# Feed-forward weights and inputs split into halves for the layer-0 feed-forward part and the layer-1 experts

## The diff under test

The feed-forward part of layer 0 makes 64 of its 72 products by halves; the eight of the first two tiles at n = 0 stay f32. ScalarE writes the upper copies of x, of each weight tile and of each product h; VectorE subtracts for the lower ones. The products of up_e in the experts are made by halves too, so that ScalarE and VectorE each treat 128x512 of rows and 128x512 of weights for every expert, where they shared one 128x512 copy of the rows between them before. Thirteen more experts' weights are loaded after the output projection of layer 1's attention, and the other fifteen later, into tiles that come free. The first head's weights of layer 1 are loaded after the last gate_up, the output weights' codes and scales after the last down, and GpSimd multiplies these after the weights of head 1 instead of before those of head 0's lower half. The views that stand for fp32r are split into several tensors.

```diff
+AHEAD = 13
+LATE = {1: 27, 3: 28, 5: 29, 7: 17, 8: 18, 10: 19, 11: 20, 13: 21, 14: 22, 16: 23, 17: 24, 19: 25, 20: 26, 22: 30, 24: 31}
...
+        if e < WRING:
+            return sg(f"moe_w{e}"), 16
+        if e < WRING + AHEAD:
+            return at("moe_ahead", 16 * AHEAD)
+        return sg(f"moe_w{LATE_NTH[e] % WRING}"), 16 * (LATE_NTH[e] // WRING + 2)
...
-            sp.wait_ge(sg("a0_gT"), H)
-            load1(0)
             sp.wait_ge(sg("attn_out"), 2 * KC)
             sp.dma_start(wmod[1], a["wmod1"]).then_inc(again("in_wmod1")[0], 16)
+            sp.wait_ge(sg("f_u"), 2 * MT)
+            load1(0)
+            sp.wait_ge(sg("f_down"), 2 * KC)
             sp.dma_start(wo_c, a["wo_codes"]).then_inc(sg("in_wo"), 16)
...
+            sp.wait_ge(sg("attn_out"), 4 * KC)
+            for e in range(WRING, WRING + AHEAD):
+                sp.dma_start(we_of(e), a["w_moe"][e]).then_inc(sg("moe_ahead"), 16)
...
-                    if e + WRING < E:
-                        sp.wait_ge(*at("moe_down", e + 1))
-                        sp.dma_start(we[e % WRING], a["w_moe"][e + WRING]).then_inc(sg(f"moe_w{e % WRING}"), 16)
+                    if e in LATE:
+                        late, r = LATE[e], LATE_NTH[LATE[e]] % WRING
+                        sp.wait_ge(*at("moe_down", before(late) + 1))
+                        sp.wait_ge(sg(f"moe_w{r}"), 16 * (LATE_NTH[late] // WRING + 1))
+                        sp.dma_start(we_of(late), a["w_moe"][late]).then_inc(sg(f"moe_w{r}"), 16)
...
+                full = n == 0 and m in in_full
+                if s >= 2 and s != 3:
                     pe.wait_ge(sg("f_h"), s - 1)
+                if not full:
+                    pe.wait_ge(*at("f_x_lo", KC * (n + 1)))
+                    pe.wait_ge(*at("f_w_lo", f_w_hi_at(m)))
                 for up in range(2):
                     if s == 3:
                         pe.wait_ge(sg("y"), KC + up + 1)
                     for k in range(KC):
-                        i = nc.tensor.matmul(ffn_bank(n, m, up)[0:r, :], lut_w[:, up * UPC + k * INTER + m * P:up * UPC + k * INTER + m * P + r],
-                                             half(h_t, k, n), start=(k == 0), stop=(k == KC - 1))
+                        w = slice(up * UPC + k * INTER + m * P, up * UPC + k * INTER + m * P + r)
+                        if full:
+                            i = nc.tensor.matmul(ffn_bank(n, m, up)[0:r, :], lut_w[:, w], half(h_t, k, n),
+                                                 start=(k == 0), stop=(k == KC - 1))
+                        else:
+                            i = by_halves(ffn_bank(n, m, up)[0:r, :], wg_h[:, w], lut_w_r[:, w], part(xf[n][0], k), part(xf[n][1], k),
+                                          k == 0, k == KC - 1)
                     i.then_inc(sg(("f_g", "f_u")[up]), 1)
...
             def down(n):
+                pe.wait_ge(*at("f_w_lo", MT - len(in_full) + 2))
                 for m in range(MT):
                     r = min(P, INTER - m * P)
-                    pe.wait_ge(sg("f_h"), n * MT + m + 1)
+                    pe.wait_ge(*at("f_h_lo", n * MT + m + 1))
                     for o in range(KC):
-                        i = nc.tensor.matmul(bank(6 + o), lut_w[0:r, 2 * UPC + m * D + o * P:2 * UPC + m * D + o * P + P],
-                                             hsb[0:r, m * 512:m * 512 + 512], start=(m == 0), stop=(m == MT - 1))
+                        c = slice(m * D + o * P, m * D + o * P + P)
+                        i = by_halves(bank(6 + o), wd_h[0:r, c], wd_l[0:r, c], hsb_h[m][0:r, :], hsb_l[0:r, m * 512:m * 512 + 512],
+                                      m == 0, m == MT - 1)
...
             def up_e(e):
-                pe.wait_ge(*at(f"moe_w{e % WRING}", 16 * (e // WRING + 1)))
-                pe.wait_ge(*at(f"moe_xT_{e % 2}", e // 2 + 1))
+                pe.wait_ge(*at("moe_w_lo", e + 1))
+                pe.wait_ge(*at("moe_x_lo", e + 1))
                 if e >= 2:
                     pe.wait_ge(*at("moe_act", e - 1))
                 for j in range(2):
                     for k in range(KC):
-                        i = nc.tensor.matmul(bank(2 + 2 * (e % 2) + j)[:, 0:CAP],
-                                             we[e % WRING][:, k * D + j * P:k * D + j * P + P],
-                                             xT[e % 2][:, k * CAP:(k + 1) * CAP], start=(k == 0), stop=(k == KC - 1))
+                        w, c = slice(k * D + j * P, k * D + j * P + P), slice(k * CAP, (k + 1) * CAP)
+                        i = by_halves(bank(2 + 2 * (e % 2) + j)[:, 0:CAP], w_h[e % 2][:, w], w_l[e % 2][:, w],
+                                      x_h[e % 2][:, c], x_l[e % 2][:, c], k == 0, k == KC - 1)
...
-            for c in range(7, 11):
-                lut_act(c)
+            lut_act(7)
+            lut_act(8)
+            lut_act(9)
+
+            def upper_x(n):
+                for k in range(KC):
+                    act.wait_ge(*norm(("n1a", "n1b")[n], "out", k))
+                    nc.scalar.activation(part(xf[n][0], k), half(h_t, k, n), ACT.Copy).then_inc(sg("f_x_hi"), 1)
+
+            def upper_gate_up(m):
+                act.wait_ge(sg("lut_done"), -(-2 * UPC // LC))
+                act.wait_ge(sg("a0_sq_rows"), 16 * H)
+                nc.scalar.activation(up_tile(wg_h, m), up_tile(lut_w, m), ACT.Copy).then_inc(sg("f_w_hi"), 1)
+
+            def upper_down():
+                act.wait_ge(sg("lut_done"), LCH)
+                act.wait_ge(sg("attn_out"), 2 * KC)
+                for j in range(2):
+                    nc.scalar.activation(down_part(wd_h, j), down_part(lut_w[:, 2 * UPC:LUTC], j), ACT.Copy).then_inc(sg("f_w_hi"), 1)
+
+            def upper_h(n, m):
+                r = min(P, INTER - m * P)
+                act.wait_ge(sg("f_h"), n * MT + m + 1)
+                nc.scalar.activation(hsb_h[m][0:r, :], hsb[0:r, m * 512:m * 512 + 512], ACT.Copy).then_inc(sg("f_h_hi"), 1)
+
+            upper_x(0)
+            lut_act(10)
...
+            upper_gate_up(2)
+            upper_gate_up(3)
             silu_f(0, 0)
             lut_act(11)
+            upper_gate_up(4)
             silu_f(0, 1)
+            upper_h(0, 0)
+            upper_gate_up(5)
+            silu_f(0, 2)
+            upper_h(0, 1)
             lut_act(12)
-            silu_f(0, 2)
             part_square_act(act, "n1b", fc, fsq)
-            for m in range(3, MT):
-                silu_f(0, m)
-            for m in range(0, 3):
-                silu_f(1, m)
+            silu_f(0, 3)
+            upper_h(0, 2)
+            silu_f(0, 4)
+            upper_h(0, 3)
+            upper_down()
+            silu_f(0, 5)
+            upper_h(0, 4)
+            upper_h(0, 5)
+            upper_gate_up(0)
+            upper_gate_up(1)
+            upper_x(1)
+            silu_f(1, 0)
+            silu_f(1, 1)
+            upper_h(1, 0)
+            silu_f(1, 2)
+            upper_h(1, 1)
             part_square_act(act, "n2a", gc, gsq)
             for m in range(3, MT):
                 silu_f(1, m)
+                upper_h(1, m - 1)
+            upper_h(1, MT - 1)
...
-                nc.scalar.activation(xT[0], bank(0), ACT.Copy).then_inc(sg("moe_xT_0"), 1)
+                nc.scalar.activation(x_h[e % 2], bank(e % 2), ACT.Copy).then_inc(sg("moe_x_hi"), 1)
+
+            def weights_e(e):
+                act.wait_ge(*weights_in(e))
+                if e >= 2:
+                    act.wait_ge(*at("moe_up_1", e - 1))
+                nc.scalar.activation(w_h[e % 2], we_of(e)[:, 0:2 * D], ACT.Copy).then_inc(sg("moe_w_hi"), 1)
...
+            weights_e(0)
+            weights_e(1)
             rows_e(0)
+            rows_e(1)
             silu_e(0)
             for e in range(E):
-                if e % 2 == 0 and e + 2 < E:
+                if e + 2 < E:
                     rows_e(e + 2)
+                    weights_e(e + 2)
...
+            def lower_x(n):
+                for k in range(KC):
+                    dve.wait_ge(*at("f_x_hi", KC * n + k + 1))
+                    nc.vector.tensor_tensor(part(xf[n][1], k), half(h_t, k, n), part(xf[n][0], k).bitcast(F32), ALU.subtract)\
+                        .then_inc(sg("f_x_lo"), 1)
+
+            def lower_gate_up(m):
+                dve.wait_ge(*at("f_w_hi", f_w_hi_at(m)))
+                if m in in_full:
+                    dve.wait_ge(sg("f_u"), m + 1)
+                nc.vector.tensor_tensor(up_tile(lut_w_r, m), up_tile(lut_w, m), up_tile(wg_h, m).bitcast(F32), ALU.subtract)\
+                    .then_inc(sg("f_w_lo"), 1)
+
+            def lower_down():
+                for j in range(2):
+                    dve.wait_ge(*at("f_w_hi", MT - len(in_full) + j + 1))
+                    nc.vector.tensor_tensor(down_part(wd_l, j), down_part(lut_w[:, 2 * UPC:LUTC], j), down_part(wd_h, j).bitcast(F32),
+                                            ALU.subtract).then_inc(sg("f_w_lo"), 1)
+
+            def lower_h(n, m):
```

(125 more changed lines are left out.)

## The program it belongs to

```python
# layer 0, feed-forward: weights are looked up in a table of 16 values
w = lut[idx]                                  # gate, up: (688, 256); down: (256, 688)
h = silu(x @ gate.T) * (x @ up.T)
y = h @ down.T
# layer 1, attention: 16 heads of 128, weights = codes * scales
# layer 1, feed-forward: 32 experts, 4 chosen for each token, at most 256 tokens for an expert
gu = einsum('ech,ehf->ecf', buf, w13)         # (32, 256, 256) x (32, 256, 256)
g, u = split(gu, 2, axis=-1)
eo = einsum('eci,eih->ech', silu(g) * u, w2)  # (32, 256, 128) x (32, 128, 256)
routed = zeros_like(x).at[tok].add(out_slots * flat_w)
```

## The kernel as it stood

| | |
|---|---|
| median of 3 runs | 1074.91 us (1073.42 to 1075.51) |
| profiled execution | 1075.46 us, span 1073.6 us, mean granted clock 0.966 |
| TensorE matmul | 1007.0 us busy, 94% of the span |
| TensorE weight load | 798.8 us, 74% |
| VectorE | 741.8 us, 69% |
| ScalarE | 557.6 us, 52% |
| GpSimd | 285.2 us, 27% |
| chain that ended last | TensorE 77%, VectorE 11%, ScalarE 3%, DMA 3%, POOL 2% |

### Profiler output for the unedited kernel

The page is one execution under the profiler, slowest core; times in us unless marked ns, Lnnn a source line. Parts: engine busy times, 40 slices in busy tenths (PEclk is TensorE's granted clock), DMA queues, the critical chain, the costliest instruction groups (busy, mean ns, idle before and its releaser), DMA issues.

```text
span 1073.6 us, 16888 instructions
## 1 busy us (share of the span) xinstructions
PE 1007.0 (94%) x5736; PEld 798.8 (74%) x5736; DVE 741.8 (69%) x1303; ACT 557.6 (52%) x1105; POOL 285.2 (27%) x246
## 2 busy tenths in 40 slices
PE   7989999999999999999979999999996998579996
PEld 5779988988898854454459899898986454368885
DVE  5789998999899859942367878777785144625334
ACT  2567778878887787721145655555563032222321
POOL 1033244324433411030022121212200005536661
PEclk8999999999999999989989999999998999879997
DMA  7097777867876950340011111111000102268856
GB/s 229 4 237 165 169 169 156 187 148 162 167 160 164 255 117 10 144 102 0 1 60 30 59 42 46 59 29 59 29 0 14 61 1 78 82 206 275 272 180 205
DMA packets 82478, 121.56 MB, mean 113 GB/s; under 512 B 26100, under 2 KB 59647, under 8 KB 81793
## 3 DMA queue, kind: packets, MB, share of 16 engines
q1 hardware_dynamic: 70368, 86.88, 26.9%
q0 software_dynamic: 12032, 34.11, 16.1%
q10 hardware_dynamic: 32, 0.00, 0.0%
HBM read 70.28 MB, written 38.04 MB: 101 GB/s over the span
## 4 chain that ended last, share of the span: by engine, by line
PE 77%; DVE 11%; ACT 3%; issue 3%; DMA 3%; POOL 2%; POOLq 0%; ACTq 0%; SPq 0%; DVEq 0%
PE psum L656 9%; PE psum L658 9%; PE psum L657 9%; PE psum L882 5%; PE psum L1069 5%; PE psum L1026 5%; PE psum L710 5%; PE psum L907 3%; PE psum L829 3%; PE psum L699 3%; PE psum L788 3%; PE psum L769 3%; PE psum L1079 2%; PE psum L838 2%; DVE arena L1534 2%
## 5 line engine op out<-in xcount | busy, mean ns | idle before, releaser
L1534 DVE SCALAR_TENSOR_TENSOR arena<-arena,par_in 128x1024 f32<-128x1024 f32 x144 | 183.4, 1283 | 32.5 <-ACT arena L1153 22.9
L656 PE MATMUL psum<-G_r,arena_r 128*128 128x512 f32 x320 | 132.8, 415 | 4.6 <-DVE G_r L1627 4.1
L657 PE MATMUL psum<-G_r,arena_r 128*128 128x512 f32 x320 | 127.8, 399 | 0.0
L658 PE MATMUL psum<-G_r,arena_r 128*128 128x512 f32 x320 | 127.7, 399 | 0.0
L1986 POOL DMA_DIRECT2D arena<-arena x64 | 53.8, 983 | 207.4 <-DVE arena L1546 207.2
L1301 ACT ACTIVATE arena<-psum,small 128x256 f32<-128x256 f32 x128 | 59.4, 474 | 87.3 <-DVE small L1692 87.3
L1143 ACT ACTIVATE arena<-psum 128x1024 f32<-128x1024 f32 x48 | 49.3, 1027 | 62.0 <-PE psum L658 61.5
L656 PE MATMUL psum<-arena_r 128*128 128x256 f32 x256 | 77.9, 304 | 2.2 <-DVE arena_r L1717 1.5
L2002 POOL TENSOR_TENSOR arena_r<-arena,arena_r 128x512 fp32r<-128x512 f32 x16 | 20.7, 1294 | 214.7 <-ACT arena_r L1270 214.7
L656 PEld LDWEIGHTS psum<-G_r,arena_r 128*128 128x128 f32 x320 | 61.4, 192 | 18.7 <-DVE G_r L1627 4.9
L2035 POOL DMA_INDIRECT out_rows<-arena x64 | 62.7, 979 | 47.3 <-DVE arena L1880 25.0
(11 more groups left out here) (239 smaller groups left out, 2355.9 us busy)
## 6 DMA issues: line engine op xcount, KB each, us to landing
arena<-arena POOLq DMA_DIRECT2D x64, 256.0 KB, 5.7
arena<-in_w_moe SPq DMA_DIRECT2D x33, 384.0 KB, 4.2
slot_rows<-nowhere SPq DMA_DIRECT2D x16, 576.0 KB, 4.6
arena<-slot_rows SPq DMA_DIRECT2D x32, 288.0 KB, 4.0
arena<-bands SPq DMA_DIRECT2D x16, 528.0 KB, 4.3
sq_rows<-arena POOLq DMA_DIRECT2D x16, 512.0 KB, 7.4
arena<-in_w_qkvz SPq DMA_DIRECT2D x16, 384.0 KB, 3.9
arena<-in_qkv_codes SPq DMA_DIRECT2D x16, 384.0 KB, 3.3
```

What stands on the lines that cost most here:

```text
L656: nc.tensor.matmul(dst, w_l, x_h, start=start, stop=False, skip_group_check=True)
L657: nc.tensor.matmul(dst, w_h, x_l, start=False, stop=False, skip_group_check=True)
L658: return nc.tensor.matmul(dst, w_h, x_h, start=False, stop=stop, skip_group_check=True)
L1534: nc.vector.scalar_tensor_tensor(by_batch(dst), by_batch(u[s])[:, :, j:j + S], par_in[:, bass.ds(M_CW + (w * H + h) * TAPS + j, 1)], by_ba ...
```

## On the chip

New time over old: 0.9967, so close to no change.

| | before | after |
|---|---|---|
| median | 1075.23 us (20 runs) | 1070.85 us (20 runs, 1063.9 to 1075.02) |
| ratio, 95% interval | | 0.9967 (0.9951 to 0.9982) |
| profiled execution | 1075.46 us, span 1073.6 us | 1072.2 us, span 1070.4 us |

The kernel became 0.33% faster, 3.5 us by the ratio and 4.4 us by the medians, where 1060 us, 15 us less, had been forecast. One run of before, of 2586 us, stands far off the others and does not move the median.

The account below looks back on a forecast made before the run. Both changed stages were taken as bound by TensorE: 10.2 us from the feed-forward part and 10.5 from the experts, 20.7 minus 5.7 of losses, give 15 us, so 1060 us, 8 times in 10 between 1053 and 1070.

Parts of the forecast that it names:

- 10.2 us of cheaper products in the feed-forward part: Feed-forward part: three half matmuls make 0.70 us a product against 0.86 in f32, saving 0.16 us on each of 64 products.
- 3 us of waiting: First feed-forward part: VectorE, 94% busy, gets some seven splitting passes before the last tiles; fifth and sixth tiles' products wait.
- 10.5 us in the experts less 1.7: Experts: period from 3.03 to about 2.70 us over 32 experts, less 1 us for VectorE and 0.7 for first expert's rows.
- 1 us for the later loads: First heads: the later loads were priced as a loss of 1 us.
- the 6.87 us for sixteen records: Feed-forward part before: sixteen records taken as four 512-column f32 products, giving 0.86 us a product.
- strongest way to the other side: Expert period 3.1 us, first feed-forward part waiting 10 us more, output weights' multiplication delaying head 2's weights some microseconds: 1080 us.
- 2.5 us of work in a period: Experts: splitting raises VectorE's 1.44 us an expert by 1.02 to about 2.5 us, just below TensorE's 2.70 us.
- That DMA was relieved: Experts: DMA, at 0.89 of its share, is relieved by the weights loaded ahead; no separate gain was given.

## Review

### Why the prediction was wrong

The forecast was 1060 us (1053 to 1070), and the changed kernel took 1070.85 us. The sum was 10.2 us of cheaper products in the feed-forward part less 3 us of waiting, 10.5 us in the experts less 1.7, and 1 us for the later loads before the first heads of layer 1's attention. The direction held; the sum was some 11 us too good. Its readings of the trace hold but for a word: the 6.87 us for sixteen records, read as four products, are eight, as an f32 product leaves two records, and 0.86 us each is right for eight.

**The step that failed: the sum had no term for GpSimd's multiplication of the output weights at its new place, and it cost 9.4 us there.** This is the main cause. The change moved this product of the output weights by their scales, one instruction of 128x4096, out of the feed-forward part, where a part of its tile now holds halves, and put it behind the weights of head 1 of layer 1's attention. There it begins 0.06 us before VectorE's multiplication of 128x2 in the softmax, and that small operation, 0.17 us as a rule, lasts 8.85 us, until GpSimd is through. TensorE waits 8.3 us for the transposes behind it, its granted clock is 0.50 from 560 to 565 us, around the end of the wait, and head 1 takes 25.8 us instead of 16.5. With all but 16 columns of the product left out, the small operation took 0.18 us, head 1 16.2 us and the kernel 1064.33 us in place of 1070.85. With the kernel before changed in this order alone, the small operation took 8.86 us and the kernel 1085.06 us, 9.9 us more by the medians and 8.4 by the ratio (1.0048 to 1.0108 of before). The forecast did name this multiplication in its strongest way to the other side, but as something that would delay the second head's weights by some microseconds. These were in time: they were done at 561.3 us in the trace after, and were split only at 575. The harm came through VectorE, which waited for no result of GpSimd's. The later loads themselves, priced at 1 us, made one wait of 0.9 us before head 0.

The trace of before held the warning, in a small form. Its timeline at the same place in head 1:

```profile
555.05 1.85 POOL L1998 TENSOR_TENSOR arena<-arena 128x768 f32<-128x768 f32 x1
555.10 1.83 DVE L1692 TENSOR_SCALAR small<-small 128x2 f32<-128x2 f32 x1
```

The view of the line in before (shortest, median and longest in ns):

```profile
L1692 DVE TENSOR_SCALAR small<-small x64: 168/170/1826, 555.1 to 819.9; 128x2 f32<-128x2 f32 x64
```

There GpSimd's product of one head's weights held the same operation for 1.83 us; its median over 64 was 0.17 us. Put 8.9 us in the place of 1.85 and 7 of the 9.4 us can be read off. In the old place, the timeline of the kernel before reads:

```profile
468.54 0.68 DVE L323 TENSOR_TENSOR arena<-cst,small 128x512 f32<-128x512 f32 x1
...
468.72 9.20 POOL L2008 TENSOR_TENSOR arena<-arena,G 128x4096 f32<-128x4096 f32 x1 [2.98 <-DMA G<-in_wo_scales]
...
471.49 0.68 DVE L1621 TENSOR_TENSOR arena<-psum,arena 48x512 f32<-48x512 f32 x1 [2.28 <-PE psum L829]
```

From 468.7 to 477.9 us VectorE had only these two operations to do, one that had begun 0.2 us earlier and one with an operand in PSUM, in 0.68 us, and TensorE was busy with the modulation's products. That the old place was nearly free fits the run with the order alone changed: its head 1 took 9.0 us more, and the kernel 8.4 to 9.9.

**The terms of the experts held.** Forecast were a period of 2.70 us and 8.8 us in all (10.5 less 1.7); the period was 2.72 us, and from the first transposes to the last down product 8.0 us were won (99.98 to 91.98 us). With the up products back in f32 and all loads left as they are in the changed kernel, the period was 3.03 us again and the same way took 100.14 us. VectorE, forecast at 2.5 us of work in a period, was 15.25 us busy from 960 to 980 us at a period of 2.72, which is 2.1 us, and TensorE was busy for all 20 us. That DMA was relieved gave nothing to f32 products; whether the halves, which at the same loads would have had a DMA share of some 0.99 (0.89 x 3.03 / 2.72, an estimate), needed it is open.

**The feed-forward part's loss was too small in the sum.** Forecast was a gain of 7.2 us (10.2 less 3), or 6.2 with the later loads. In the two profiles it is 4.4 us by head 1. Profiles of the same code differ here: from the part's first product to head 1's weights four with the new feed-forward part took 103.9, 104.0, 105.1 and 105.2 us, and two with the old one 108.3 and 106.2 (the second without the multiplication in this part); by their means the gain is 2.7 us. The products did become cheaper as forecast: the second half, where nothing waits, went from 38.9 us to 32.6, which is 6.3 us for 36 products at a forecast 5.8. But the first half ended 2.8 us late although 16 of its products were 2.6 us cheaper in all, so 5.4 us were lost there and not 3. VectorE, already 94% busy, got the splitting in front of the norm, and TensorE waited 1.32 and 4.74 us behind it, where it had waited 0.95. The granted clock has a part as well: with the same two waits the first half took 36.1 us in the changed kernel and 39.1 in the one with the product in sixteen pieces, where the clock from 470 to 475 us was 0.63 and not 0.96. Both causes are read off the traces; no run put the splitting at another place. Another 0.9 us went where ScalarE could split the next input only behind the first head's weights, which are now loaded after the last gate_up: this is the wait that had been priced at 1 us.

The rest is small and was not tried by itself: heads 2 to 15 took 1.0 us more (223.2 us in all four profiles with the change, 222.3 in both without it), and its cause stays open. The end took 1.6 us less, which is within what profiles of these kernels differ by there (25.1 to 27.4 us).

Put together, by the two profiles: 4.4 won in the feed-forward part, 9.4 lost in head 1, 1.4 lost from there to the experts, 8.0 won in the experts and 1.6 after them, is 3.2 us. Without the loss in head 1 it would have been 12.6 us. The run with the multiplication left out but for 16 columns was 10.9 us below before by the medians and 12.7 by the ratio (0.9882, with an interval from 0.9815 to 0.995), which fits but does not fix it to the microsecond. Against the forecast 15 us, head 1 makes 9.4 of the difference of 11.8 in the profiles, the feed-forward part with its loads 1.8 and the experts 0.8; the rest gave 0.2 back.

### What to carry to other kernels

When an instruction is moved to another time, look at what the other engines do at the new place, and not only at who waits for its result: a long GpSimd instruction can hold a tiny VectorE operation on the critical chain for its whole length. In a trace, look for operations whose longest time is many times their median, as here 8.85 us against 0.17; busy time counts such holding as work. If the work has to stand there, cut it into short pieces: with sixteen, head 1 got back 6.6 of 9.6 us and the kernel 4.3 by the medians (6.0 by the ratio), though the pieces together took 11.43 us and the whole 8.89.

### What the runs showed of the hardware

VectorE's 128x2 multiplication from and to SBUF lasted as long as GpSimd's instruction that had begun 0.01 to 0.06 us before: 1.83 us beside 1.85, 8.85 beside 8.89, 8.86 beside 8.89, 0.70 and 0.77 beside pieces of a 128x256 product. Not every operation is held: a product with one operand in PSUM, begun at 471.5 us in the middle of GpSimd's 9.20 us in the kernel before, took 0.68 us. Cutting has a price of its own: sixteen pieces of 128x256 took 0.72 to 0.78 us each and 11.43 us together, for what one instruction did in 8.89.

The Trainium skill has this in its page SBUF — State Buffer, in the section "Who interferes with whom": VectorE and GpSimd share a pair of ports, the one that starts first has it for its whole instruction and the other blocks fully; tensor_scalar between SBUF operands can take it, an operation with one operand in SBUF and no two-port mode does not. The trace agrees, with 8.85 us beside 8.89, and 0.68 us for the product with an operand in PSUM.

By halves and with all operands ready, a product of 128x128 by 128x512 cost 0.70 us against 0.86 in f32, and one by 128x256 0.35 us against 0.43. The gain is small for each, and the splitting puts two passes of 0.6 to 0.7 us for each 128x512 on two other engines.
